# A banded attention and feed-forward kernel: the order of the context stage, of the key placement, of the hand-over, and who ends two tiles

## The diff under test

The context of a round becomes one stage, behind the values and the turn of x1, and the weight products that stood between its halves move ahead of it. ScalarE places the keys of the block after next before the first exponentials of a round, in all rounds. At the hand-over all four first products of group 0 stand ahead of the whole last context, and the turn and the transposes of W2 follow directly; ScalarE copies W2 before x1. In the last group ScalarE ends tiles 0 and 1 (as scale times z plus shift, with a store on its own queue), VectorE tiles 2 and 3; the additions of epsilon of the first three tiles move from VectorE to GpSimd. The declarations of the new buffers and semaphores are left out of the diff.

```diff
                     sp.wait_ge(yo_scaled, 1)
                 sp.dma_start(out_v[:, g * GT:(g + 1) * GT, :], yo[:, g % 2, :, :]).then_inc(stored[g % 2], 16)
             g = GROUPS - 1
-            for tiles in LAST:
+
+            for tiles in LAST[1:]:
                 a, e = tiles[0], tiles[-1] + 1
-                sp.wait_ge(yo_made, GT * (g - 1) + e)
+                sp.wait_ge(yo_made, GT * (g - 1) + e - len(LAST[0]))
                 sp.dma_start(out_v[:, g * GT + a:g * GT + e, :], yo[:, g % 2, a:e, :]).then_inc(stored[g % 2], 16)
             sp.wait_ge(stored[0], 16 * GROUPS // 2)
             sp.wait_ge(stored[1], 16 * (GROUPS // 2 - 1 + len(LAST)))
@@ -358,16 +365,15 @@
                         if m == BLOCKS - 1 and j % 2 == 1:
                             mm.then_inc(scored, 1)
 
-            def attend(b, half):
-                if half == 0:
-                    pe.wait_ge(p_turned, 2 * (b + 1))
-                    pe.wait_ge(v_placed, NQ * (b + 1))
-                    if b == 0:
-                        pe.wait_ge(vx_ones, VB)
-                    else:
-                        pe.wait_ge(normalised, b)
+            def attend(b):
+                pe.wait_ge(p_turned, 2 * (b + 1))
+                pe.wait_ge(v_placed, NQ * (b + 1))
+                if b == 0:
+                    pe.wait_ge(vx_ones, VB)
+                else:
+                    pe.wait_ge(normalised, b)
                 e = NQ * (HD + 1)
-                for i in range(half * MATES // 2, (half + 1) * MATES // 2):
+                for i in range(MATES):
                     for w in range(KB):
                         for j in range(NQ):
                             r = slice(QB * j, QB * (j + 1))
@@ -380,8 +386,7 @@
                                 o, v = cx_ps[r, (2 * i + 1) * e:(2 * i + 2) * e], vx[:, b % 2, i, 3, j, :, :]
                             mm = pe.matmul(o, pT[:, b % 2, j, i * KB + w, :], v, start=(w == 0),
                                            stop=(w == KB - 1), skip_group_check=True)
-                if half == 1:
-                    mm.then_inc(attended, 1)
+                mm.then_inc(attended, 1)
 
             def project_out(b):
                 if b > 0:
@@ -468,19 +473,20 @@
                 scores(b + 1)
                 if 1 <= b < B - 3:
                     project_out(b - 1)
-                compose(1)
                 if b == 0:
                     pe.wait_ge(rowb_made, 1)
+                    compose(3)
+                elif b < B - 3:
+                    compose(2)
+                else:
+
                     compose(1)
-                elif b >= B - 3:
-
                     project_out(b - 1)
-                attend(b, 0)
-                compose(1)
+                    compose(1)
+                values(b + 1)
                 if b >= 2:
                     turn_x1(b - 2)
-                values(b + 1)
-                attend(b, 1)
+                attend(b)
                 compose(2)
                 if b + 3 < B:
                     project(b + 3)
@@ -490,16 +496,15 @@
             ff_in(0, 0)
             ff_in(0, 1)
             ff_in(0, 2)
-            attend(b, 0)
+            ff_in(0, 3)
+            attend(b)
             project_out(b - 1)
-            ff_in(0, 3)
-            ff_in(1, 0)
-            attend(b, 1)
             turn_x1(b - 2)
             pe.wait_ge(w2t_copied, 1)
             for i in range(FI):
                 mm = pe.transpose(w2_ps[:, i * D:(i + 1) * D], w2t[:, i * P:(i + 1) * P], ident[:, :])
             mm.then_inc(w2_ready, 1)
+            ff_in(1, 0)
             ff_in(1, 1)
             project_out(b)
             pe.wait_ge(w2_copied, 1)
@@ -609,11 +614,8 @@
 
                 if b + 2 < B:
                     place_q(b + 2)
-                if b == -1:
-                    place_k(1)
+                    place_k(b + 2)
                 exponentials(b + 1, 0)
-                if 0 <= b < B - 2:
-                    place_k(b + 2)
                 if b >= 2:
                     copy_x1T(b - 2)
 
@@ -635,9 +637,9 @@
             gelu(0, 1)
             gelu(0, 2)
             gelu(0, 3)
-            copy_x1T(B - 3)
             act.wait_ge(w2_ready, 1)
             act.activation(w2[:, :, :].rearrange("p i d -> p (i d)"), w2_ps, ACT.Copy).then_inc(w2_copied, 1)
+            copy_x1T(B - 3)
             copy_x1T(B - 2)
             gelu(1, 0)
             gelu(1, 1)
@@ -647,6 +649,27 @@
             for g in range(2, GROUPS):
                 for i in range(FI):
                     gelu(g, i)
+
+
+            g = GROUPS - 1
+            n = g % 2
+            tiles = LAST[0]
+            a, e = tiles[0], tiles[-1] + 1
+            act.wait_ge(stored[n], 16 * (g // 2))
+            for t in tiles:
+                act.wait_ge(mv2_made, GT * g + t + 1)
+                act.activation(neg_mean[:, t:t + 1], mv2[:, n, t, 0:1], ACT.Copy, scale=-1.0).then_inc(mean_negated, 1)
+            act.wait_ge(rstd2_made, g + 1)
+            for t in tiles:
+                act.wait_ge(mean_negated, t + 1)
+                act.activation(shift2[:, t:t + 1], neg_mean[:, t:t + 1], ACT.Identity,
+                               scale=rstd2[:, n, t:t + 1]).then_inc(shift2_made, 1)
+            for t in tiles:
+                act.wait_ge(shift2_made, t + 1)
+                act.activation(yo[:, n, t, :], zz[:, n, t, :], ACT.Identity, bias=shift2[:, t:t + 1],
+                               scale=rstd2[:, n, t:t + 1]).then_inc(yo_last, 1)
+            act.wait_ge(yo_last, len(tiles))
+            act.dma_start(out_v[:, g * GT + a:g * GT + e, :], yo[:, n, a:e, :]).then_inc(stored[n], 16)
 
         @block.vector
         def _(dve):
@@ -820,12 +843,14 @@
                 for t in tiles:
                     dve.wait_ge(stats2_made, GT * g + t + 1)
                     dve.bn_aggr(mv2[:, n, t, :], stats2[:, n, t, :]).then_inc(mv2_made, 1)
-                add_eps(g, tiles[0], tiles[-1] + 1)
+                if tiles[-1] == GT - 1:
+                    add_eps(g, tiles[0], tiles[-1] + 1)
             dve.wait_ge(stored[g % 2], 16 * (g // 2))
             for k, tiles in enumerate(LAST):
-                dve.wait_ge(rstd2_made, g + k + 1)
-                for t in tiles:
-                    scale_tile(g, t)
+                if k > 0:
+                    dve.wait_ge(rstd2_made, g + k + 1)
+                    for t in tiles:
+                        scale_tile(g, t)
 
         @block.gpsimd
         def _(pool):
@@ -927,9 +952,15 @@
                                ALU.mult).then_inc(yo_scaled, 1)
             g = GROUPS - 1
             pool.wait_ge(yo_made, GT * (g - 1))
-            for k, tiles in enumerate(LAST):
-                pool.wait_ge(var2_eps, g + k + 1)
+            n = g % 2
+            for k, tiles in enumerate(LAST[:-1]):
+                c = slice(tiles[0], tiles[-1] + 1)
+                pool.wait_ge(mv2_made, GT * g + tiles[-1] + 1)
+                pool.tensor_tensor(veps2[:, n, c], mv2[:, n, c, 1], epsc[:, c], ALU.add).then_inc(last_eps, 1)
+                pool.wait_ge(last_eps, k + 1)
                 power(g, tiles[0], tiles[-1] + 1)
+            pool.wait_ge(var2_eps, g + 1)
+            power(g, GT - 1, GT)
 
 
 def shape_constants():
```

More of the change, by code:

```diff
@@ L131, in block_kernel @@
         rstd2 = sb("rstd2", [P, 2, GT])
+        neg_mean = sb("neg_mean", [P, GT])
+        shift2 = sb("shift2", [P, GT])
         yo = sb("yo", [P, 2, GT, D])
@@ L243, in block_kernel @@
         var2_eps = sem("var2_eps")
+        last_eps = sem("last_eps")
         rstd2_made = sem("rstd2_made")
         yo_made = sem("yo_made")
+        mean_negated = sem("mean_negated")
+        shift2_made = sem("shift2_made")
+        yo_last = sem("yo_last")
         yo_centred = sem("yo_centred")
```

## The computation

```python
# x: 8 blocks of 256 tokens x 128; 16 heads of 8; window 16
qkv = x @ w_qkv.T + b_qkv
scores = q @ k.T / sqrt(8) + sliding_mask(256)      # |i - j| <= 8
ctx = softmax(scores) @ v
x = layernorm(x + ctx @ w_out.T + b_out)
w = softmax(top_k(logits, 32));  W = einsum('k,kir,kro->io', w, A[idx], B[idx])   # for W1 and W2
x = layernorm(x + gelu(x @ W1) @ W2)
```

## Where the time went without the edit

| | before |
|---|---|
| time, median of 3 (lowest to highest) | 116.05 us (115.71 to 116.28) |
| the profiled execution's own time | 115.32 us |
| its span | 113.5 us |
| granted TensorE clock, mean | 0.993 |
| busy PE / DVE / ACT / POOL | 94% / 76% / 66% / 55% |
| chain that ended last: PE / DMA / DVE / ACT / issue | 43% / 25% / 12% / 12% / 4% |

### Profiler output for the unedited kernel

One profiled execution on the slowest core, in us unless ns is written; L12 is line 12 of the kernel. 1 busy time (PEld: TensorE's weight loads), 2 busy tenths in 40 slices (PEclk: granted clock), 3 DMA queues, 4 the chain that ended last, 5 costly groups with the idle time before them and its releaser, 6 DMA issues.

```text
span 113.5 us, 4053 instructions
## 1 busy us (share of the span) xinstructions
PE 106.2 (94%) x1674; PEld 77.3 (68%) x1674; DVE 85.8 (76%) x203; ACT 74.5 (66%) x138; POOL 61.9 (55%) x100
## 2 busy tenths in 40 slices
PE   5999999999999999899999999999989999999930
PEld 2677574586576478478558747768758999898920
DVE  2395999939997998996999699999547277537491
ACT  4179957839599889897989789448973180806200
POOL 8862263232499599569939939922551721301960
PEclk9999999999999999999999999999999999999997
DMA  2899989876897897970000000000000000220033
GB/s 70 263 309 355 303 258 308 247 263 196 237 318 217 270 286 211 313 255 9 0 6 0 6 0 0 6 0 6 0 6 0 0 3 28 70 79 14 0 92 92
DMA packets 10673, 14.46 MB, mean 127 GB/s; under 512 B 1056, under 2 KB 6560, under 8 KB 10656
## 3 DMA queue, kind: packets, MB, share of 16 engines
q1 hardware_dynamic: 10368, 13.88, 39.0%
q10 hardware_dynamic: 288, 0.33, 0.8%
HBM read 13.16 MB, written 1.05 MB: 125 GB/s over the span
## 4 chain that ended last, share of the span: by engine, by line
PE 43%; DMA 25%; DVE 12%; ACT 12%; issue 4%; POOL 1%; POOLq 1%; ACTq 0%
DMA parts<-in_weights 22%; PE ps L442 9%; ACT vx L571 5%; PE ps L356 5%; PE ps L381 3%; PE ps L424 3%; DVE top L695 3%; DMA xT<-in_x_t 3%; PE ps L435 3%; PE ps L436 2%; PE ps L437 2%; PE ps L403 2%; PE ps L416 2%; PE ps L393 2%; PE ps L337 2%
## 5 line engine op out<-in xcount | busy, mean ns | idle before, releaser
L424 PE MATMUL ps<-parts 128*128 128x512 f32 x44 | 23.2, 623 | 0.0
L571 ACT ACTIVATE vx<-v_sb 32x512 f32<-32x512 f32 x32 | 21.3, 665 | 1.8 <-DVE v_sb L658 1.1
L695 DVE TENSOR_REDUCE top<-ps 128x16 f32<-128x768 f32 x16 | 15.2, 947 | 6.3 <-PE ps L356 6.3
L862 POOL TENSOR_TENSOR widl<-parts,widh 128x512 fp32r<-128x512 f32 x10 | 12.9, 1286 | 8.3 <-ACT widh L586 8.3
L558 ACT ACTIVATE qx<-ps,bqm,small_sb 128x256 f32<-128x256 f32 x28 | 13.5, 564 | 4.9 <-PE ps L356 4.7
L855 POOL TENSOR_TENSOR parts<-parts,wcol 128x256 f32<-128x256 f32 x16 | 9.6, 616 | 12.4 <-DMA parts<-in_weights 11.2
L697 DVE TENSOR_TENSOR pr<-ps,top 128x768 f32<-128x768 f32 x16 | 15.3, 957 | 0.6
L381 PEld LDWEIGHTS ps<-vx,pT 128*32 128x32 f32 x768 | 9.7, 111 | 8.8 <-issue 8.5
L578 ACT ACTIVATE pr<-pr 128x768 f32<-128x768 f32 x16 | 13.4, 842 | 3.2 <-DVE pr L697 3.2
L356 PEld LDWEIGHTS ps<-kx,qx 32*128 32x128 f32 x512 | 15.4, 187 | 0.0
L703 DVE STREAM_TRANSPOSE pT<-pr 128x768 f32<-128x768 f32 x16 | 15.0, 942 | 0.2 <-ACT pr L578 0.2
(11 more groups left out here) (94 smaller groups left out, 188.1 us busy)
## 6 DMA issues: line engine op xcount, KB each, us to landing
parts<-in_weights SPq DMA_DIRECT2D x32, 320.0 KB, 4.1
xr<-in_x SPq DMA_DIRECT2D x8, 128.0 KB, 3.8
xT<-in_x_t SPq DMA_DIRECT2D x7, 128.0 KB, 4.6
out<-yo SPq DMA_DIRECT2D x3, 256.0 KB, 2.3
v_masks_sb<-in_v_masks SPq DMA_DIRECT2D x1, 200.0 KB, 3.5
late_sb<-in_late ACTq DMA_DIRECT2D x1, 192.0 KB, 3.5
xT<-in_x_t ACTq DMA_DIRECT2D x1, 128.0 KB, 3.2
wqkT<-in_w_qk_t SPq DMA_DIRECT2D x1, 128.0 KB, 3.1
```

Of the source, the lines that this page charges most:

```text
L424: mm = pe.matmul(w_ps, parts[:, c % RING, 0:D], parts[:, c % RING, D:], start=start, stop=stop, skip_group_check=True)
L571: act.activation(vx[r, b % 2, :, :, :, u, 0:HD].rearrange("p i w j d -> p (i w) j d"), v_sb[r, :, :].rearrange("p m (j d) -> p m j d", j=N ...
L695: dve.tensor_reduce(t3, s4, AX.X, ALU.max).then_inc(max_found, 1)
L862: pool.tensor_tensor(widl[:, n, :], parts[:, c % RING, D:], widh[:, n, :], ALU.subtract).then_inc(wide_low, 1)
```

## Forecast, written ahead of the run

The prediction took TensorE to bound about 38 to 63 us, with weight DMA and ScalarE before, mainly VectorE to 77 us. Rounds 1.3, hand-over 0.7 and end 0.35 summed to 2.35 us: 116.05 to 113.7 us, range 112.7 to 115.2.

## On the chip

Run time went down by 4.2%.

| | before | after |
|---|---|---|
| time, median | 115.88 us | 111.09 us |
| ratio after to before, 95% interval | | 0.9575 (0.9533 to 0.9618) |
| span of the profiled execution | 113.5 us | 109.0 us |

The account below looks back on a forecast made before the run.

Parts of the forecast that it names:

- which rounds count: Rounds: TensorE carries the chain of waits only from about 38 to 63 us, so three rounds gain, 1.3 us.
- 0.43 us a round: Middle rounds: leaving the context's first half and TensorE's wait before x1 is turned both go, in three rounds 1.3 us.
- The 0.19 us for leaving the context: Middle rounds: two weight products take 1.05 us behind the context's first half, 0.86 ahead of it; this 0.19 us goes.
- The wait ahead of the turn of x1: Middle rounds: TensorE stands 0.35 or 0.13 us until the keys are placed; with keys sooner this should go.
- VectorE passes the gain on: Rounds: VectorE had 1.07 us to spare, so it follows, and the gain passes through its own unchanged stretch.
- The hand-over: 0.7 us forecast: Attention to feed-forward: TensorE's 0.53 us wait for the first GELU is filled and one 0.19 us switch goes: 0.7 us.
- The residual of block 6: Hand-over: this residual comes later, which the prediction took to be hidden; no size given.
- The end: 0.35 us forecast: Last group: VectorE loses two epsilon additions of 0.17 us before the last power; GpSimd's own fit in before: 0.35 us.
- The way to the other side: Turns of x1: late keys or x1 hold up the whole context, 0.35 us on each of five, 117.8 us; slower: 0.07.

## Looking back

### Why the prediction came out too small

The direction was right, the size was off by half: 2.35 us forecast, 4.8 measured in the medians and 4.5 in the traces.

**The main cause.** TensorE paced the rounds from the first one on, and each round became shorter, because the context is entered and left once and because x1 is turned without a wait. Up to the last placing of values that gave 2.58 of the 4.5 us. Cutting the context in two again, all else changed, made the six rounds 1.67 us longer and the time 112.53 us against 110.89; placing the keys late again made them 1.91 us longer and the time 113.12. Together that is more than the rounds gained (3.13 us), so the two parts work on each other.

**The step that failed: which rounds count.** The prediction counted three rounds, from 38 us on, because the chain of waits ran through weight DMAs and ScalarE before. But TensorE was busy for 10.00 of 10.00 and 12.00 of 12.00 us there, and rounds 0 and 1, in which no x1 is turned, fell by 0.34 and 0.33 us. With the context in two halves again they grew by 0.36 and 0.34 us, and with the single stage alone, put into the kernel before, they fell by 0.31 and 0.33, so it was the single stage that shortened them. They are 0.67 us that the sum did not have.

**The term that was too small: 0.43 us a round.** Rounds 2 to 4 gave 0.64, 0.67 and 0.50 us, 1.81 in place of 1.3. The 0.19 us for leaving the context was right; the context itself also fell from 1.30 to 1.16 us in one stage, which the prediction did not see. The wait ahead of the turn of x1 was put at 0.24 us, the mean of 0.35 and 0.13; the keys alone, placed sooner in the kernel before, took 0.30, 0.53 and 0.32 us from these rounds. The prediction had left out that the turn takes 0.41 us behind such a wait and 0.22 without it: 0.35 and 0.13 us with this 0.19 make 0.54 and 0.32. In rounds 3 and 4 the two parts did not add up in full; in round 4 the output projection then stood 0.11 us ahead of its start, the rest stays open.

**Right: VectorE passes the gain on.** It had time to spare in the middle rounds and then took over: it was ahead of its times in the kernel before by 2.58 us at the first maximum of the seventh set of scores and by 2.64 us one round later. TensorE's own lead went on growing there, to 3.53 us at the first feed-forward product, but its context then waited for values.

**The hand-over: 0.7 us forecast, 1.22 measured, and not by the forecast's terms.** The forecast added the 0.53 us for which TensorE stood for the first GELU and one switch of 0.19 us. But ScalarE still needs its time from the last placing of values to the first GELU, and the first products of group 1, the second 512 tokens, start 2.68 us behind the end of that placing before and after. What became shorter is the work from there to the first second-layer product, 3.62 us before and 2.40 after: the second half of the context, the turn and the transposes of W2 now stand ahead of it, in the former wait and in the place of the fourth product of group 0. The whole context does most of it: with the single stage alone in the kernel before, and the fourth product where it was, the second stretch took 2.57 us. With the old hand-over in the changed kernel the two stretches were 2.68 and 3.61 us again.

The residual of block 6, which comes later now, was taken to be hidden. It is not: VectorE adds it and takes its statistics ahead of the division that ends the last context, and TensorE stands 0.25 us for the last output projection.

**The end: 0.35 us forecast, 0.35 measured up to the last scaling, by luck.** The forecast had two additions of 0.17 us that VectorE loses ahead of the last power, with GpSimd's own additions beside it. VectorE's last addition ended only 0.15 us sooner behind TensorE's products (2.83 in place of 2.98 us). The other 0.20 us lie between it and the last scaling (0.67 in place of 0.87 us): GpSimd had stood about 0.35 us ahead of the last power, which then took 0.79 us; now it comes there without a pause, its own additions on the chain, and the power takes 0.60. Another 0.26 us came with the last store, which the prediction did not have. With the old end put back the whole end took 0.62 us longer. Whether the 0.26 us come from two stores instead of three on SyncE's queue was not tried by itself.

**The way to the other side** named a whole context held up by late keys. It is real, though it did not happen in the change: with one stage alone, keys late and the turn ahead of the values, the four rounds that turn x1 became 0.51 to 0.77 us longer and the time was 115.97 us, ratio 1.0036 (0.9991 to 1.0081) to before. With the values moved ahead of the turn and the keys still late, the rounds sum to 54.97 us in place of 57.89. So the order behind the values and the sooner keys are what let the single stage pay.

### What to carry to other kernels

Measure the same point of each round in the trace, and hold the chain of waits against the gaps of the engine: a chain that leads through a DMA does not mean that the engine behind it has time to spare. Count a saving for each round up to the one from which another engine sets the pace. A wait that another engine sets need not become shorter to be worth something: look for the work behind it that can stand ahead of it. Before work is merged into one stage behind a wait, see that the wait is gone: here the merge alone won nothing, the sooner keys alone 1.3%, the whole change 4.2%.

### What the runs showed of the hardware

The 96 products of a context, 32 columns wide, take 1.16 us in one stage and 1.30 us in two; two full-width products behind such a stage take 1.05 us where they take 0.86 otherwise.

The start-up ahead of the first scores took between 7.34 and 8.30 us in the eight traces, with the same code there. Between the changed kernel (7.62 us) and the one with the old end (8.30 us) the first products of TensorE differ: the same two of the projection take 0.43 us in one and 0.85 us in the other, with a granted clock of 1.00 in the rows of both, so that the cause stays open. Lengths between two points of one trace were the better measure for terms below 1 us.
